# Filter table on GpSimd, batch-norm factors first on VectorE, a later fetch of the attention weights

## What was changed

The filter table's first two steps, its scaling and its split into float16 parts go to GpSimd: the sum and its negative before the border memsets, the rest behind them and ahead of the other memsets and masks. VectorE keeps two maxima and a reciprocal, done after the 3x3 weights are scaled. VectorE's first work is now the batch norms' factors. The fetch of the attention's weights is issued by ScalarE after the two activations that wait for the convolution's weights.

```diff
-TAB_STEPS = 9
+TAB_STEPS = 5
 # GpSimd
             nc.gpsimd.tensor_tensor(pair_off[:, :], ident[:, :], pair_mean[:, :], ALU.subtract).then_inc(masks, 1)
+            pool.wait_ge(taps_in, 16)
+            nc.gpsimd.tensor_tensor(dwt[:, :], taps_raw[:, 0:KS * KS], taps_raw[:, KS * KS:], ALU.add).then_inc(tab_step, 1)
+            pool.wait_ge(tab_step, 1)
+            nc.gpsimd.tensor_scalar(dwa[:, :], dwt[:, :], -1.0, None, ALU.mult).then_inc(tab_step, 1)
             nc.gpsimd.memset(win_f[:, :, 0:HALO, :], 0.0).then_inc(borders, 1)
...
                 nc.gpsimd.memset(tile[:, 1:PW - 1, 0::PW - 1], 0.0).then_inc(borders, 1)
+            pool.wait_ge(early, 1)
+            pool.wait_ge(tab_scale, 4)
+            nc.gpsimd.tensor_scalar(tab_rows, dwt[0:C].rearrange("p (a b) -> p b a", a=KS), tmp[0:C, 0:1], None, ALU.mult).then_inc(tab_step, 1)
+            pool.wait_ge(tab_step, 3)
+            nc.gpsimd.tensor_copy(tab16[:, :, 0], tab[:, :]).then_inc(tab_step, 1)
+            pool.wait_ge(tab_step, 4)
+            nc.gpsimd.tensor_tensor(tab16[:, :, 1], tab[:, :], tab16[:, :, 0], ALU.subtract).then_inc(tab_step, 1)
             nc.gpsimd.memset(eps6[:, :], ATT_EPS).then_inc(early, 1)
 # ScalarE
             act.dma_start(conv_raw[:, :], conv_in).then_inc(conv_w_in, 16)
-            act.dma_start(att_raw[:, :], att_in).then_inc(att_w_in, 16)
...
             nc.scalar.activation(rsq[:, :], rsq[:, :], ACT.Exp, scale=-0.5).then_inc(set_log, 1)
+            act.dma_start(att_raw[:, :], att_in).then_inc(att_w_in, 16)
 # VectorE
-            dve.wait_ge(taps_in, 16)
-            dve.wait_ge(early, 1)
-            (nine steps: sum, negative, magnitude, maximum, floor, reciprocal, tab, tab16 high, tab16 low)
             dve.wait_ge(conv_w_in, 16)
             dve.wait_ge(set_log, 2)
...
             nc.vector.tensor_tensor(mid, mid, w1f, ALU.add).then_inc(w3_ready, 1)
+            dve.wait_ge(tab_step, 2)
+            nc.vector.reduce_max(tmp[:, 3:4], dwt[:, :], AX.X).then_inc(tab_scale, 1)
+            nc.vector.reduce_max(tmp[:, 4:5], dwa[:, :], AX.X).then_inc(tab_scale, 1)
+            dve.wait_ge(tab_scale, 2)
+            steps["tab_scale"] = 2
+            then(tab_scale, nc.vector.tensor_scalar(dw_scale[:, :], tmp[:, 3:4], tmp[:, 4:5], 1e-30, ALU.max, ALU.max))
+            then(tab_scale, nc.vector.reciprocal(tmp[:, 0:1], dw_scale[:, :]))
```

More of the change, by code:

```diff
@@ L234, in conv_and_linear_attention @@
         w3_ready, w3_scaled, w3_high = sem("w3_ready"), sem("w3_scaled"), sem("w3_high")
-        tab_step, table_out = sem("tab_step"), sem("table_out")
+        tab_step, tab_scale, table_out = sem("tab_step"), sem("tab_scale"), sem("table_out")
         band_in = [sem(f"band_in{g}") for g in range(C // GRP)]
@@ L434, in _ @@
                 nc.gpsimd.memset(tile[:, 1:PW - 1, 0::PW - 1], 0.0).then_inc(borders, 1)
+            first = (BLK - 1) * PITCH + ROWS
+            tab_rows = tab[:, first:first + KS * PITCH].rearrange("p (b f) -> p b f", f=PITCH)[:, :, 0:KS]
+            pool.wait_ge(early, 1)
[5 more added lines that the diff above has]
+            nc.gpsimd.tensor_tensor(tab16[:, :, 1], tab[:, :], tab16[:, :, 0], ALU.subtract).then_inc(tab_step, 1)
             nc.gpsimd.memset(eps6[:, :], ATT_EPS).then_inc(early, 1)
```

## The program it belongs to

```python
def gn(v): ...                     # 32 groups of 2 channels, normalised per image
def conv_block(x):                 # x is gn(x)
    rep = silu(bn1(conv3x3(x, w3)) + bn2(conv1x1(x, w1)))
    y = rep + dwconv7x7(x, dw7) + dwconv7x7(x, dwk)
    return silu(bn3(y))
def attention_block(x): ...        # linear attention with 8 heads, two layer norms, an MLP
x = x + conv_block(gn(x))          # x: 16 x 64 x 56 x 56, float32
x = x + attention_block(gn(x))
```

## Where the time went without the edit

| what | value |
|---|---|
| median of 3 runs | 139.99 us (138.71 to 151.74) |
| the profiled execution: its time, and the span of its slowest core | 139.37 us, 137.6 us |
| spans of the 8 cores | 134.4 to 137.6 us |
| PE / DVE / ACT / POOL busy | 118.0 / 99.5 / 92.3 / 64.3 us |
| chain that ended last: PE / DVE / ACT / issue / DMA / POOL | 64 / 18 / 7 / 4 / 4 / 1 % |

### Its profile

The page is one execution under the profiler, slowest core; times in us unless marked ns, Lnnn a source line. Parts: engine busy times, 40 slices in busy tenths (PEclk is TensorE's granted clock), DMA queues, the critical chain, the costliest instruction groups (busy, mean ns, idle before and its releaser), DMA issues.

```text
span 137.6 us, 3830 instructions; the slowest of 8 cores (134.4 to 137.6 us)
## 1 busy us (share of the span) xinstructions
PE 118.0 (86%) x1459; PEld 75.9 (55%) x1459; DVE 99.5 (72%) x238; ACT 92.3 (67%) x199; POOL 64.3 (47%) x95
## 2 busy tenths in 40 slices
PE   0793988999899999999974868999999999999910
PEld 0572666577599997769763647765433333342300
DVE  0299999999968766988955999998434365777650
ACT  3015069968164546779729993988999998878750
POOL 7998009590330000088306996104556953677000
PEclk9999999999999999999999995999999999999995
DMA  3994369999929850000000000000000001044234
GB/s 66 215 299 165 68 147 170 156 165 171 162 44 179 194 100 7 0 5 5 0 0 0 5 2 5 0 0 5 2 0 0 5 0 33 2 106 92 67 71 100
DMA packets 12401, 9.69 MB, mean 70 GB/s; under 512 B 800, under 2 KB 11744, under 8 KB 12384
## 3 DMA queue, kind: packets, MB, share of 16 engines
q1 hardware_dynamic: 12096, 8.62, 32.1%
q10 hardware_dynamic: 288, 0.83, 2.2%
HBM read 7.76 MB, written 1.69 MB: 69 GB/s over the span
## 4 chain that ended last, share of the span: by engine, by line
PE 64%; DVE 18%; ACT 7%; issue 4%; DMA 4%; POOL 1%; DVEq 0%; ACTq 0%
PE bank L1538 12%; PE bank L1567 11%; PE bank L1807 5%; PE bank L1769 4%; PE bank L1815 4%; PE bank L1758 4%; DVE bn L990 4%; DMA taps_raw<-taps 4%; PE bank L1519 4%; PE bank L1784 3%; PE bank L1793 3%; PE bank L1692 3%; PE bank L1680 2%; PE bank L1551 2%; PE bank L1744 2%
## 5 line engine op out<-in xcount | busy, mean ns | idle before, releaser
L1492 PE MATMUL bank<-ones 128*128 128x256 f16 x126 | 17.1, 292 | 6.6 <-POOL pair_off L426 4.3
L1492 PEld LDWEIGHTS bank<-ones 128*128 128x128 f16 x126 | 12.5, 106 | 10.1 <-POOL pair_off L426 4.3
L1567 PE MATMUL bank<-arena,t_hi 112*128 112x128 f16 x128 | 14.5, 218 | 0.4 <-issue 0.4
L1538 PE MATMUL bank<-pad_hi,conv_w 64*64 64x448 f16 (+1 forms) x288 | 14.5, 329 | 0.2 <-issue 0.2
L1567 PE MATMUL bank<-arena,t_lo 112*128 112x128 f16 x128 | 14.5, 217 | 0.0
L475 POOL TENSOR_TENSOR pad_lo<-win_f,pad_hi 128x448 f16<-128x448 f32 x7 | 10.1, 1457 | 9.2 <-ACT pad_hi L643 9.2
L535 POOL TENSOR_TENSOR y_all<-y_all,arena 128x448 f32<-128x448 f32 (+1 forms) x8 | 8.2, 1020 | 12.0 <-ACT arena L789 12.0
L1567 PEld LDWEIGHTS bank<-arena,t_hi 112*128 112x128 f16 x128 | 12.2, 96 | 1.0 <-issue 1.0
L668 ACT ACTIVATE y_low<-bank 98x256 f32<-98x256 f32 x16 | 6.1, 383 | 9.8 <-PE bank L1567 8.4
L1567 PEld LDWEIGHTS bank<-arena,t_lo 112*128 112x128 f16 x128 | 12.3, 96 | 0.0
L503 POOL TENSOR_TENSOR xbuf<-xbuf,yb 128x448 f32<-128x448 f32 x6 | 7.1, 1205 | 7.3 <-ACT yb L680 7.3
(11 more groups left out here) (224 smaller groups left out, 327.7 us busy)
## 6 DMA issues: line engine op xcount, KB each, us to landing
arena<-table SPq DMA_DIRECT2D x16, 224.0 KB
xbuf<-x SPq DMA_DIRECT2D x4, 392.0 KB, 7.5
xbuf<-x SPq DMA_DIRECT2D x3, 448.0 KB, 10.0
out<-xbuf SPq DMA_DIRECT2D x12, 112.0 KB, 2.3
conv_raw<-conv_in ACTq DMA_DIRECT2D x1, 456.0 KB, 5.8
att_raw<-att_in ACTq DMA_DIRECT2D x1, 352.0 KB, 9.5
xbuf<-x SPq DMA_DIRECT2D x1, 224.0 KB, 10.0
out<-xbuf SPq DMA_DIRECT2D x4, 56.0 KB, 2.0
```

The lines of the kernel that those rows point to most:

```text
L1492: nc.tensor.matmul(bank[at][:, 0:2 * P], idle[:, 0:P], idle, start=True, stop=True)
L1538: mm = nc.tensor.matmul(bank[CONV_BANKS[u % 2][img]][h, 0:width(u)], conv_w[rows, w_half, 3 * a + b, :], pixels(tile[rows], u, half, a, b) ...
L1567: mm = nc.tensor.matmul(dst, tile[:, c, s * STRIP:s * STRIP + M], taps, start=(s == 0 and half == 0), stop=(s == 1 and half == 1))
```

## Measured

Change in run time: +1.2%.

The changed kernel took 141.35 us (median of 6 runs, 140.68 to 141.99); four of the six runs of the kernel before beside it took 138.71 to 140.59 us. The ratio after to before is 1.0117, 95% interval 1.0078 to 1.0156: 1.2% slower.

The account below looks back on a forecast made before the run. VectorE's ordered work was taken as the bound, with TensorE's long stage behind it. A 0.9 us gain there, cut to about 0.6 by GpSimd's path, gave 138.8 us from near 139.4, range 137.5 to 140.2.

Parts of the forecast that it names:

- GpSimd's 7.40 us of idle time: GpSimd before the 3x3 weights' scaling: slack used up by wait and table, path gains only 0.3 to 0.8 us.
- the adverse case: Table steps cost GpSimd 3 us or more, tail past 21.4 us, scaled weights 0.7 us later, time 140.3 us.
- The batch norms' factors would start on VectorE at 7.43 us: VectorE's head: factors start when the exponential they need ends, 7.43 us instead of 9.19, about 1.75 us earlier.
- Two maxima, a floor and a reciprocal: VectorE, between scaled weights and statistics: about 0.85 us added, at 0.20 us each; statistics start near 10.85 us.
- The attention weights would land near 12 to 13 us: Later fetch: weights land near 12 to 13 us, their squares are not read before 15 us.
- the input, which was not to hold the statistics: Loads ahead of VectorE's statistics: practically all in by 13 us, last chunk needed near 14, so no hold.
- The filter bands would come 2 to 3 us later: Bands read some 2 to 3 us later; depthwise products, from 36 us on, should not feel it.
- The gain of 0.6 us: Whole kernel: 0.9 us on VectorE's path, cut to about 0.6 by GpSimd's, 0.4% of the time.
- the time moved by less than 2%: Whole kernel's time: change within 2% either way, chance 0.90.

## Afterwards

### Why the prediction was wrong

**The main cause.** The table's move put GpSimd behind a VectorE result that comes at 11.90 us on the slowest core, and with it the memsets of the two depthwise tiles, which ran from 9.70 to 13.04 us before and from 17.62 to 20.96 us after. There they met VectorE's four float32 writes of padded pixels, which TensorE transposes ahead of its first convolution, and the two engines took turns: the first write waited for both memsets, and the third and fourth, now late, waited for GpSimd's scaling of the 3x3 weights and its first low pixel halves. The four writes took 5.88 us instead of 2.24, and TensorE's first convolution started at 27.88 us instead of 23.75. With only the two memsets put ahead of GpSimd's wait, the writes took 2.21 to 2.24 us on all cores and the ratio to the kernel before was 0.9955 (0.9892 to 1.0019) instead of 1.0117 (1.0078 to 1.0156). With only these memsets delayed in the old kernel, the writes took 5.81 to 5.84 us and the ratio was 1.0231 (1.0071 to 1.0390, from two executions). So the collision is both enough for the loss and needed for it. The later fetch of the attention weights is not the cause: with it alone put back at the start the ratio was 1.0136 (1.0043 to 1.0229). Nor is TensorE's clock: with 18 idle matmuls instead of 4 in TensorE's wait, the slowest core kept 2.4 GHz from 16 to 28 us, and its first convolution still started at 26.78 us.

The Trainium skill, "SBUF — State Buffer", section "SBUF: two separate sides", says that VectorE and GpSimd share one pair of SBUF ports as an exclusive lock: a VectorE instruction in a two-port mode and a GpSimd instruction exclude each other for their whole length. The trace agrees: on the slowest core the long writes end 0.43 us after a GpSimd instruction ends, be it a memset, a scaling or a subtraction, and a write that met no long one took 0.68 us. The Trainium skill, "SBUF — State Buffer", section "Who interferes with whom", counts `tensor_scalar` among the operations that can enter a two-port mode when their operands meet its conditions; the writes are of that operation, and in which mode they ran no profile here shows. The seven statistics, for which GpSimd ran beside VectorE before and after, kept their 3.78 and 3.79 us.

**The step that failed.** The prediction forecast 138.8 us, in a range of 137.5 to 140.2; the kernel took 141.35. It said that GpSimd's 7.40 us of idle time could be used up and that its path would still gain 0.3 to 0.8 us. It asked when GpSimd's next result was needed, and not what VectorE would be doing while the displaced work ran. It let even the adverse case, a tail past 21.4 us, cost only 0.7 us, through late weights and low pixel halves. The tail (GpSimd's memsets and masks behind the table) did end at 21.48 us: the table took 2.0 us and the tail 7.4, as forecast, but the reciprocal came at 11.90 us and not at 10.85. The weights' scaling did start 0.97 us late, at 21.69; but the price came through the other engine, 3.64 us in the writes alone. The trace of the kernel before held the warning, in two VectorE operations that started beside GpSimd's making of low pixel halves and ended 0.62 and 0.44 us after it (26.11 and 29.75 us):

```profile
24.95 1.78 DVE L1052 TENSOR_TENSOR conv_w<-conv_raw,conv_w 128x576 f16<-128x576 f32 x1
...
29.18 1.01 DVE L1036 TENSOR_SCALAR win_f<-xbuf,x_stat 128x448 f32<-128x448 f32 x1
```

The first took 0.73 us in the changed kernel, where it met no such work, and the second is the padded-pixel write, whose four first runs took 2.24 us together, 0.68 to 0.70 each.

**The batch norms' factors would start on VectorE at 7.43 us, with the table gone.** They started at 8.76 on the slowest core. The end of ScalarE's exponential had been taken as fixed, but it hangs on when the convolution's weights land: ScalarE could start on them at 7.90 us, not at 6.68. Over the cores this varies from 4.5 to 7.9 us in the changed kernel and from 4.8 to 7.7 us before. While the table stood ahead of the factors it hid this spread: before, they started between 7.65 and 9.55 us. The change laid it open, so that cores with early weights gained 2 us at this point and the slowest one 0.43. The time is that of the slowest core. Whether the late fetch itself made the first weights land later is not shown; with the fetch back at the start they were used at 4.7 to 7.8 us.

**Two maxima, a floor and a reciprocal, which VectorE keeps, would add 0.85 us.** They ran from 11.15 to 11.90 us, 0.75. Right.

**The attention weights would land near 12 to 13 us and cost nothing.** On the slowest core ScalarE could start on them at 13.87 us, later than forecast, and it cost nothing there: the squares were done at 15.72 us and read at 16.02. On a core with early weights it cost 1.32 us: VectorE stood idle until these squares came, at 14.61 us. That took back much of what such a core had won, and had been priced on one core alone. Likewise the input, which was not to hold the statistics, held them for 0.32 us on that core and not at all on the slowest.

**The filter bands would come 2 to 3 us later and not be felt.** The table was issued 5 us later, at 14.15 us instead of 9.19, so the size was off, and yet it was not felt: the depthwise products, once begun, ran without a gap of note, 40.2 to 54.4 us.

**The gain of 0.6 us.** With the collision taken out, by the two memsets put ahead of GpSimd's wait, the mean was 0.45% below the kernel before, 0.6 us, but its interval holds 1. So the forecast gain may be there, and isn't shown. That the time moved by less than 2% came out as forecast; its direction did not.

**Where part of the loss came back.** The first convolution was 4.1 us late on core 1, and the end 2.1 us. By the start of the depthwise products 3.9 us were left, and at the end of the convolutions, where ScalarE takes over in the chain, 3.1 (65.12 against 62.04 us). Before, the chain had 0.42 us of issue inside the depthwise products; after, none. The last 1.0 us lies behind 62 us and was not traced to a cause.

### What to carry to other kernels

Idle time of an engine off the critical path is free only if what is moved into it, and what that pushes back, does not run beside work of another engine that it can hold up: list what the neighbour does in the new window, and look in the trace for the same operation with two durations. An instruction with no input to wait for, such as a memset, can stand ahead of a wait instead of behind it; here that alone took the loss away. When a wait moves from one engine to another, check every core: a start time that was fairly even because something longer hid its spread may come apart, as the factors' did here, from 7.65 to 9.55 us before to 5.42 to 8.76 after.

### What the runs showed of the hardware that was not expected

VectorE got no turn between two GpSimd memsets in a row. The first padded-pixel write on core 1 started at 19.08 us, during the first memset (17.62 to 19.32), and ended only at 21.39, after the second (19.26 to 20.96): 2.31 us for an operation that took 0.70 in the kernel before. With the memsets late in the old kernel it took 2.23 us in the same way. GpSimd paid too: its sum of two mask halves took 0.55 us beside these writes and 0.31 us elsewhere.

TensorE's clock fell to 1.2 GHz also without the collision. In the kernel with the two memsets ahead of GpSimd's wait, core 0 (window, length, busy of PE, PEld, DVE, ACT, POOL, PEclk, DMA share, GB/s):

```profile
16.00:17.00 1.00, 0.22 (x3) 0.00 (x0) 0.96 (x3) 0.00 (x0) 0.61 (x2) 1.00 0.29 8
17.00:18.00 1.00, 0.29 (x5) 0.28 (x5) 0.85 (x4) 0.50 (x2) 0.00 (x0) 1.00 1.01 213
...
20.00:21.00 1.00, 1.00 (x8) 0.96 (x7) 1.00 (x3) 0.97 (x5) 0.34 (x1) 0.64 0.95 171
21.00:22.00 1.00, 1.00 (x7) 1.00 (x6) 0.92 (x3) 0.75 (x3) 1.00 (x1) 0.50 0.85 173
22.00:23.00 1.00, 1.00 (x7) 1.00 (x6) 0.88 (x2) 1.00 (x2) 1.00 (x2) 0.50 1.03 170
```

TensorE was busy 0.51 us of the two from 16 to 18, and from the 21st microsecond its granted clock was 0.64 and then 0.50 (1.2 GHz) while it was full. In the kernel before, TensorE was busy 1.69 us of the same two on its slowest core, and the clock stayed whole. From first to last the 28 transposes took 4.91 or 4.92 us on five of the eight cores, against 4.13 before on the slowest: 0.8 us of a gain upstream can be lost again in this way. That the quieter stretch brought the fall was not tested in this kernel.
